# Score tiles 12 steps ahead of the transposed ones instead of 13, in an attention and gated recurrent layer

### Which function is being tuned?

```python
h = _layernorm(x) * (1 + ca) + sa
# attention on h
scores = einsum('bhqd,bhkd->bhqk', Q, K) / sqrt(16)
probs = softmax(scores)
combined = probs * where(arange(L) == 0, 0.5, 1.0)
out = einsum('bhqk,bhkd->bhqd', combined, V)
x = x + ga * (out @ Wo.T + bo)
h = _layernorm(x) * (1 + cb) + sb
# recurrence over the batches (c starts as in_c)
f, i, g = sigmoid(xt @ wf.T + c @ uf.T + bf), sigmoid(...), tanh(...)
c = f * c + i * g
x = x + gb * tanh(h @ wo.T + c_final @ uo.T + bo)
```

### What was edited?

`LEAD` is 12, so the prologue has 12 steps of score tiles and the last batch makes them in 52 of its steps. A group's maxima are complete one step later, and so their reduction and split move from place 3 to place 4 of a group, `maxT` from 4 to 5, the transfers from 5 to 6. Dense items that stood in place 5 go to place 4. `FIRST_MAXT` stays at step 61 of the prologue's count.

```diff
-LEAD = 13
+LEAD = 12
...
     def of_steps(self):
-        free = [i for i in range(STEPS) if i % KT not in (2, 4)]
+        free = [i for i in range(STEPS) if i % KT not in (2, 5)]
...
             if self.qkv or hp < GROUPS - 1:
-                plan.append((hp * KT + 4, "maxT", hp))
+                plan.append((hp * KT + 5, "maxT", hp))
...
-FIRST_MAXT = STEPS - LEAD + KT + 2
+FIRST_MAXT = STEPS - LEAD + KT + 1
...
                     of_next = ph.qkv or hp < GROUPS - 1
-                    if kt == 3 and of_next:
+                    if kt == 4 and of_next:
                         split_maxima(ph, hp, 0)
...
                 for i in range(STEPS):
-                    if i % KT == 3 and (ph.qkv or i // KT < GROUPS - 1):
+                    if i % KT == 4 and (ph.qkv or i // KT < GROUPS - 1):
                         split_maxima(ph, i // KT)
...
                     hp, kt = divmod(i, KT)
-                    if kt == 5 and (ph.qkv or hp < GROUPS - 1):
+                    if kt == 6 and (ph.qkv or hp < GROUPS - 1):
                         place_maxima(ph, hp)
```

### What does the profiler show before the change?

How to read it: one execution, slowest core, us unless ns; L and a number is a source line. 1 busy time by engine, 2 the same in 40 slices (tenths; PEclk the granted TensorE clock), 3 DMA queues, 4 the chain that set the end, 5 groups by cost and what they waited for, 6 DMA issues and landing times.

```text
span 1054.9 us, 16565 instructions
## 1 busy us (share of the span) xinstructions
PE 1002.5 (95%) x5840; PEld 501.8 (48%) x5840; DVE 828.0 (78%) x1524; ACT 654.4 (62%) x1231; POOL 297.1 (28%) x414
## 2 busy tenths in 40 slices
PE   5899999999999999999999999999999999999893
PEld 4654344433344444454354454555444335554782
DVE  6588977898899888787898887676788996621578
ACT  3106777677777767767777767555676776556142
POOL 4114443255243432000444413020341112101600
PEclk9967999999999999999999999999999999999997
DMA  6824124121412331121512421021212110001604
GB/s 248 192 79 85 36 70 132 35 77 45 122 32 68 92 116 32 46 69 44 117 31 72 147 76 58 7 71 36 77 32 72 32 32 2 11 32 56 233 1 160
DMA packets 58147, 78.56 MB, mean 74 GB/s; under 512 B 20817, under 2 KB 39121, under 8 KB 57041
## 3 DMA queue, kind: packets, MB, share of 16 engines
q1 hardware_dynamic: 57872, 77.11, 25.1%
q10 hardware_dynamic: 192, 0.39, 0.2%
HBM read 44.97 MB, written 27.26 MB: 68 GB/s over the span
## 4 chain that ended last, share of the span: by engine, by line
PE 86%; DVE 10%; issue 1%; ACT 1%; DMA 1%; SPq 0%; DVEq 0%; ACTq 0%
PE acc L488 23%; PE scoresT L469 18%; PE scores L446 16%; DVE max_half L824 6%; PE scoresT L503 5%; PE scoresT L505 4%; PE scoresT L504 4%; PE scoresT L513 2%; PE scoresT L522 2%; PE scoresT L515 2%; PE scoresT L514 2%; PE scoresT L549 2%; PE scores L503 1%; PE scores L505 1%; PE scores L504 1%
## 5 line engine op out<-in xcount | busy, mean ns | idle before, releaser
L824 DVE TENSOR_REDUCE max_half<-scores 128x1 f32<-128x512 f32 x1024 | 645.5, 684 | 137.9 <-PE scores L446 136.7
L705 ACT ACTIVATE probs<-scoresT 128x512 f32<-128x512 f32 x1024 | 546.0, 600 | 190.1 <-PE scoresT L469 188.8
L446 PE MATMUL scores<-stack 48*128 48x512 f32 x1024 | 287.9, 440 | 15.0 <-DVE max_half L824 12.2
L488 PE MATMUL acc<-probs,v_now 128*32 128x512 f32 x2048 | 273.4, 606 | 0.0
L469 PE MATMUL scoresT<-stack 51*128 51x512 f32 x1024 | 264.4, 479 | 2.3 <-ACT probs L705 1.9
L469 PEld LDWEIGHTS scoresT<-stack 51*128 51x128 f32 x1024 | 107.3, 186 | 219.9 <-ACT probs L705 184.7
L446 PEld LDWEIGHTS scores<-stack 48*128 48x128 f32 x1024 | 138.7, 189 | 122.0 <-DVE max_half L824 109.0
L1287 POOL TENSOR_SCALAR max_parts<-neg_max 128x16 bf16<-128x16 f32 x31 | 6.4, 206 | 283.6 <-DVE neg_max L833 279.2
L488 PEld LDWEIGHTS acc<-probs,v_now 128*32 128x32 f32 x2048 | 40.7, 108 | 78.7 <-issue 47.0
L503 PE MATMUL scoresT<-f_hi,w_hi 128*128 128x512 f32 x134 | 59.6, 445 | 5.1 <-DVE f_lo L892 5.1
L505 PE MATMUL scoresT<-f_hi,w_lo 128*128 128x512 f32 x134 | 53.5, 399 | 0.0
(11 more groups left out here) (220 smaller groups left out, 972.8 us busy)
## 6 DMA issues: line engine op xcount, KB each, us to landing
stack<-halves SPq DMA_DIRECT2D x378, 64.0 KB, 2.8
halves<-parts SPq DMA_DIRECT2D x32, 512.0 KB, 2.9
x<-in_x SPq DMA_DIRECT2D x4, 1024.0 KB, 7.7
xn<-in_x SPq DMA_DIRECT2D x3, 1024.0 KB, 5.9
x_spill<-x SPq DMA_DIRECT2D x3, 1024.0 KB, 4.4
pre_spill<-attn SPq DMA_DIRECT2D x12, 256.0 KB, 2.0
stack<-pre_spill SPq DMA_DIRECT2D x3, 1024.0 KB, 7.4
probs<-x_spill SPq DMA_DIRECT2D x12, 256.0 KB, 10.2
```

The lines of the kernel that those rows point to most:

```text
L446: mm(scores[m % BANKS][:, :], q_of(slot, h)[0:STACK, kt * P:(kt + 1) * P], k_of(slot, h)[0:STACK, kh * HALF:(kh + 1) * HALF], start=True, ...
L488: one = mm(acc[j:j + 32, :], v_now[:, kt, head * VW:head * VW + 32], probs[:, step % (LAG + 1), h, qh * HALF:(qh + 1) * HALF], start=(kt = ...
L705: run(probs[:, step % (LAG + 1), h, qh * HALF:(qh + 1) * HALF], scoresT[ph.turn(m)[0]], ACT.Exp).then_inc(exp_done, 1)
L824: v.tensor_reduce(max_half[:, hp % 2, col:col + 1], scores[m % BANKS][:, :], AX.X, ALU.max).then_inc(scores_used, 1)
```

### How fast was the old version?

| | before |
|---|---|
| time, median of three | 1058.58 us |
| profiled execution | 1056.78 us, span 1054.9 us |
| TensorE busy | 1002.5 us (95%) |
| VectorE busy | 828.0 us (78%) |
| ScalarE busy | 654.4 us (62%) |
| GpSimd busy | 297.1 us (28%) |
| chain that ended last, by engine | PE 86%, DVE 10% |

### Did it help?

Faster: a run takes 0.69% less time than it did.

The changed kernel takes 1053.23 us (median of 18 runs, 1049.05 to 1058.95) against 1060.22 us before (18 runs, 1056.69 to 1068.63). The ratio of the two is put at 0.9931, with a 95% interval from 0.9907 to 0.9954: 7.3 us faster, between 4.9 and 9.9. The 18 runs before include the three that gave 1058.58 us above. The profiled execution took 1052.47 us, its span is 1050.6 us.

The account below looks back on a forecast made before the run. TensorE was taken to bound the kernel up to about 970 us, VectorE's maxima the opening. From 1058.6 us, 2.4 to 3.0 saved less 0.9 returned nets 1.5 to 2.1: 1056.8 us, 8 in 10 between 1052.8 and 1060.8.

Parts of the forecast that it names:

- an outcome that had been given 0.28: Whole kernel: the changed kernel is faster than before by over 0.3%; chance 0.28.
- One step of maxima leaves the opening: Opening, before the first transposed tile: one step of four score tiles fewer on VectorE's chain of maxima, 2.4 to 3.0 us shorter.
- It comes back as 0.9 us in the last batch: Step 51 of the last batch: TensorE is full, so the returned step costs four passes of 512 columns, about 0.9 us.
- The later maxima stay off the path: Between opening and end: maxima load one step later, with two steps (about 7 us) instead of three, and should cost nothing.
- The risk named: Batches 1 to 3: maxima queue behind a dense tile's split on Pool; 24 groups waiting 0.4 us each give about 1066 us.
- TensorE sets the pace and VectorE has slack: First dense stretch to about 970 us: TensorE is busy nearly throughout, while VectorE has slack.
- which side work of VectorE falls on light steps: Dense items moving from place 5 to 4 of a group shift VectorE's extras, by perhaps 2 us either way.

### Why was the prediction right in its direction and short in its size?

The forecast was 1056.8 us, between 1052.8 and 1060.8, about 1.8 us faster and likely (0.62) within 0.3% of before. Measured were 1053.23 us and a gain of 0.69% (7.3 us, interval 4.9 to 9.9), an outcome that had been given 0.28. That the time lies in the range, near its lower end, is partly luck: the kernel before took 1060.22 us in the later runs and not the 1058.58 us that the forecast started from, and the measured ratio on 1058.58 us would be 1051.3 us, below the range.

The main cause is the new places, not the shorter distance. Put into the kernel before with its distance of 13 kept, the new places of the dense items and of the maxima made it 5.6 us faster (ratio 0.9947, 0.9916 to 0.9977). They help because side work of VectorE no longer falls on steps in which TensorE has little to do: this is shown for about 3.8 of the 5.7 us that the traces give for the places, and not tried apart for the other 1.9. The shorter distance adds the smaller part, 1.7 us by the two ratios: about the 1.5 to 2.1 us forecast for it, though the intervals leave it wide open.

- **One step of maxima leaves the opening, 2.4 to 3.0 us.** The right mechanism, and right for the stretch that it was read from: from the bare maxima to the first transposed tile the chain took 17.92 us before and 15.52 us after, 2.40 us less. From the first score tile to the first copy of an output it was 68.5 us before and 66.9 us after, only 1.6 us less, but single traces scatter: four with a distance of 13 have 68.5 to 72.3 us, three with 12 have 65.7 to 66.9 us, with different lengths of half clock. What the distance is worth in the opening stays open between 1.6 and 6.6 us.
- **It comes back as 0.9 us in the last batch.** Right. The last batch's group from step 49 to 57, which gets the extra score tiles, went from 31.66 to 32.50 us, 0.84 us; with the distance of 13 and only the new places it took 31.77 us.
- **The later maxima stay off the path.** Right for the change as made: between the first and the last copy of an output, no wait of TensorE over 0.15 us in the changed kernel's trace was for them; all 17 were for VectorE's reading of score tiles or ScalarE's exponentials. The risk named, that GpSimd splits the maxima behind a dense tile, is real, and the later place of the transpose is what keeps it harmless. With the distance of 12 and the transpose, the dense items and the transfers left in their old places, TensorE waited 13 times and 20.2 us in all for the split, and the time was 1092.6 us, 30 us slower than before.
- **TensorE sets the pace and VectorE has slack; which side work of VectorE falls on light steps is worth perhaps 2 us either way.** This step failed, in its size: the effect was named, but the sum put it at nothing, and it measured 5.6 us. The slack was an average. In a step whose only dense item is the small transpose of the maxima, four maxima (2.48 us) and two sums of gates (0.68 + 0.69 us) are more than TensorE's work (about 2.5 us from one step's first product to the next's), and there are only three banks of scores to wait in; in the next step VectorE idled 2.42 us beside a gate of TensorE, which gives nothing back. In the changed kernel a gate stands in that step. The group around it shortened by 0.81, 0.81 and 0.79 us in the three batches. Delaying the two sums by one step in the kernel before, with nothing else touched, shortened the same groups by 0.88, 0.86 and 0.85 us; the same delay in the changed kernel put them on the light step and lengthened the groups by 1.31, 1.33 and 1.31 us.
- **What the sum left out.** The reduction of the maxima (0.18 us) stood straight behind the normalised output's work, where it put VectorE's next maxima back by 0.10 us, and moved to a step in which VectorE has time to spare: 0.09 us in most groups. Put back together with GpSimd's split, with the other places new and the distance at 13, it took that gain away (28.83 us became 28.91 us in a common group), 1.7 us in all by the traces (5.7 less 4.0).

The parts of the 5.7 us of the places, by the traces: 2.4 us in the three groups from step 41 to 49; 1.2 us in the three from step 57 on, where the last gates of a batch moved from step 61 to 60 (0.32, 0.32 and 0.60 us; what in them did it was not tried apart); 0.8 us in the first batch, below; 1.3 us of reductions in the other groups. Of these, 2.1 us (what the three groups from step 41 kept with the reduction put back) and the 1.7 us of the reduction were tried; the other 1.1 us from step 57 on and the 0.8 us were not. With 1.6 us of the opening in the pair of traces, less 0.7 us at the end (0.84 less 0.11) and 0.2 us in the first batch's group from step 57 to 65 (23.79 us, against 23.58 us with the distance of 13), that makes 6.4 us of the measured 7.3.

How the error could have been seen: the page has TensorE busy for 95% of the span, and such a row can hold waiting that is not shown as idle. In the step of the small transpose, two score products take 0.77 us, against 0.40 us of the pair ahead of them, and no idle time is shown; the second starts 0.11 us after VectorE has read the bank that it needs, so this is read here as waiting for VectorE, without a run that tests it. The Trainium skill, "Trainium Kernel Development and Optimization", section Performance Expectations, calls matmul busy time a bad metric for how close a kernel is to its roofline, because matmuls are pipelined. These traces agree as far as they go: the same 5840 products count 1002.5 us busy before and 998.5 us after.

### What carries over to other kernels?

Where two engines are near to each other in load, compare them step by step, not by their share of the span: a small operation of the second engine can cost most of its time on a step where the first has little, and little or nothing one step later beside a large product (here the two sums, 1.37 us, cost 0.86 us in the kernel before and 1.32 us in the changed one). So place side work behind heavy items, and test it by moving that work alone by one step. When a producer's result is needed by a fixed place in the order, moving the producer later needs the consumer moved too, by as much as the queue in between can hold it up.

### What did the runs show of the hardware that was not expected?

Waits of TensorE of one length cost quite different times. With the distance of 12 and the transpose of the maxima left in place 4, TensorE waited 1.66 us at 142 us; the stretches around it (busy us of PE, PEld, DVE, ACT and POOL, with the instructions, then PEclk, DMA share, GB/s) show what followed:

```profile
142.00:144.00 2.00, 0.34 (x3) 0.10 (x2) 1.29 (x2) 1.08 (x2) 1.46 (x5) 1.00 0.22 82
144.00:149.00 5.00, 5.00 (x22) 2.12 (x22) 2.52 (x4) 2.43 (x5) 0.00 (x0) 0.66 0.21 77
149.00:154.00 5.00, 5.00 (x29) 2.21 (x27) 2.64 (x5) 3.25 (x6) 1.90 (x2) 1.00 0.15 57
```

The granted clock was 0.66 on average right after it, since TensorE was at 1.2 GHz in part of the stretch and at 2.4 GHz in the rest, and that group became 2.72 us longer. Of the twelve waits of 1.56 to 1.76 us, six were followed by such a fall of the clock, and their groups grew by 2.40 to 4.19 us; behind the other six the clock stayed at 1.00, and their groups grew by 0.93 to 1.28 us. What decides between the two is not shown. The twelve groups together grew by 23.6 us, nearly all of the 24.6 us by which the span of this run (1079.5 us) exceeds that of the kernel before. It was the fastest of the six runs (1081.32 us); the other five have a lower granted clock over the run, 0.952 to 0.961 against its 0.967.

The clock also fell once in the changed kernel's profiled run, where the kernel before kept it:

```profile
550.00:554.00 4.00, 3.31 (x19) 1.22 (x17) 4.00 (x7) 2.77 (x6) 1.38 (x1) 0.99 0.02 4
554.00:561.00 7.00, 7.00 (x29) 2.12 (x28) 5.24 (x11) 3.66 (x7) 1.77 (x2) 0.52 0.01 4
```

Ahead of it VectorE was busy for all of 4 us and TensorE for 3.31. The group around it took 1.92 us more than before; the same group took 1.90 us more in the run with the new places and the distance of 13, and in all other profiled runs the clock stayed up in it. So the spans of single traces differ by 2 us for this reason, and groups tell more than spans. All four profiled runs with the new places of the dense items and the transpose have such a fall in steps 9 to 17 of batch 1, batch 2 or both, and none of the three with the old places has one there; whether the new places bring it on was not tried, and the 5.7 us of the places leave it out.

In the first batch a group, from step 9 to 17, was 0.75 us shorter after. There VectorE normalises two tiles a step; in the kernel before, two of these pairs met GpSimd's work:

```profile
125.96 1.15 DVE L867 TENSOR_SCALAR xn<-xn,mean_var,rstd 128x256 f32<-128x256 f32 x2
...
129.42 1.09 DVE L867 TENSOR_SCALAR xn<-xn,mean_var,rstd 128x256 f32<-128x256 f32 x2
```

GpSimd's rounding of a tile ran at the same time (126.35 to 126.97 us, 0.62 us). After, the pairs are the short ones and GpSimd's operation is the one that is longer. On VectorE:

```profile
125.14 0.72 DVE L867 TENSOR_SCALAR xn<-xn,mean_var,rstd 128x256 f32<-128x256 f32 x2
...
128.18 0.72 DVE L867 TENSOR_SCALAR xn<-xn,mean_var,rstd 128x256 f32<-128x256 f32 x2
```

and on GpSimd:

```profile
125.49 0.85 POOL L1173 TENSOR_SCALAR f_hi<-whole 128x512 fp32r<-128x512 f32 x1 [7.97 <-ACT whole L738]
```

The two pairs became 0.80 us shorter, about what the group gained; that this is the cause was not tried alone, and what decides which of the two engines is held up is not shown. The Trainium skill, "GPSIMD Engine Reference", section Key points, says that GpSimd shares its memory interfaces with VectorE and contends with those of VectorE's instructions that run in a two-port mode or have two inputs in that memory. The trace fits it, with 1.15 us against 0.72 us for VectorE's pair and 0.85 us against 0.62 us for GpSimd's operation; no run shows in which mode VectorE's operation ran.
